# Scaling of the probabilities moved to ScalarE, with a new order of the copies in the attention turns

## What was changed

ScalarE, and no longer VectorE, multiplies the exponentials by the inverse row sum (`normalise`). Both engines' orders change with it: in the pair turns the transposes come one stage later, and the high and low parts of fetched tiles 0 and 1 come after both exponentials of the last pair's turn. In the last stage `normalise` is put between the copies.

```diff
--- before.py
+++ after.py
@@ -761,6 +761,11 @@
                                      bias=neg_shift[:, n % 2:n % 2 + 1],
                                      accum_out=row_sum[:, n % 2:n % 2 + 1]).then_inc(s_exp, 1)
 
+            def normalise(b, n):
+                act.wait_ge(s_inv, NT * b + n + 1)
+                nc.scalar.activation(prob[:, n % 2, :], prob[:, n % 2, :], ACT.Copy,
+                                     scale=row_inv[:, n % 2:n % 2 + 1]).then_inc(s_scaled, 1)
+
             def split_pt(b, n):
                 act.wait_ge(s_fetch, 16 * (NT * b + n + 1))
                 if at_start(b):
@@ -803,20 +808,26 @@
                         nc.scalar.activation(first_all(up_hi, chunk, half), by_half(ps[:, KC * half + chunk, :]),
                                              ACT.Identity, bias=u_bias[:, chunk:chunk + 1]).then_inc(s_u0hi, 1)
                 exponent(0, 0)
+                normalise(0, 0)
                 for n, name in enumerate(("S1", "S3", "S2", "S4")):
                     act.wait_ge(s_gsum, n + 1)
                     nc.scalar.activation(tv_hi[:, SUMS[name], :], g_raw(name), ACT.Copy).then_inc(s_gshi, 1)
                 for n in range(1, 4):
                     exponent(0, n)
+                    normalise(0, n)
                 split_pt(0, 0)
                 split_pt(0, 1)
                 exponent(0, 4)
+                normalise(0, 4)
                 split_pt(0, 2)
                 exponent(0, 5)
+                normalise(0, 5)
                 split_pt(0, 3)
                 exponent(0, 6)
+                normalise(0, 6)
                 split_pt(0, 4)
                 exponent(0, 7)
+                normalise(0, 7)
                 split_v(0, 0)
                 split_v(0, 1)
                 split_v(0, 2)
@@ -837,23 +848,28 @@
                 for p in range(1, PAIRS):
                     if p >= 2:
                         copy_s125(b, p - 1)
-                        if p >= 3:
-                            split_pt(b, 2 * p - 6)
+                        normalise(b, 2 * p - 4)
+                        normalise(b, 2 * p - 3)
                         copy_s1(b, p)
-                    if p >= 3:
-                        split_pt(b, 2 * p - 5)
                     copy_s12(b, p)
                     exponent(b, 2 * p - 2)
                     exponent(b, 2 * p - 1)
+                    if p >= 3:
+                        split_pt(b, 2 * p - 6)
+                        split_pt(b, 2 * p - 5)
                 copy_s125(b, PAIRS - 1)
+                normalise(b, 4)
+                normalise(b, 5)
                 split_pt(b, 2)
                 split_v(b, 0)
                 split_pt(b, 3)
                 exponent(b, NT - 2)
                 split_v(b, 1)
                 split_pt(b, 4)
+                normalise(b, NT - 2)
                 exponent(b, NT - 1)
                 split_v(b, 2)
+                normalise(b, NT - 1)
                 split_pt(b, 5)
                 split_v(b, 3)
                 split_v(b, 4)
@@ -1136,9 +1152,6 @@
 
                 dve.wait_ge(s_exp, NT * b + n + 1)
                 nc.vector.reciprocal(row_inv[:, n % 2:n % 2 + 1], row_sum[:, n % 2:n % 2 + 1]).then_inc(s_inv, 1)
-                dve.wait_ge(s_inv, NT * b + n + 1)
-                nc.vector.tensor_scalar(prob[:, n % 2, :], prob[:, n % 2, :], row_inv[:, n % 2:n % 2 + 1], None,
-                                        ALU.mult).then_inc(s_scaled, 1)
 
             def transpose_blocks(b, n):
                 if not (at_start(b) and n < 2):
@@ -1287,19 +1300,20 @@
                 u_stage(b)
                 for p in range(1, PAIRS):
                     e22(b, p - 1)
-                    if p >= 3:
-                        split_pt(b, 2 * p - 6)
                     e11(b, p)
+                    if p >= 2:
+                        transpose_blocks(b, 2 * p - 4)
                     e12(b, p - 1)
                     if p >= 2:
                         transpose_blocks(b, 2 * p - 3)
-                    if p >= 3:
-                        split_pt(b, 2 * p - 5)
                     e21(b, p - 1)
                     inverse(b, 2 * p - 2)
-                    transpose_blocks(b, 2 * p - 2)
                     inverse(b, 2 * p - 1)
+                    if p >= 3:
+                        split_pt(b, 2 * p - 6)
+                        split_pt(b, 2 * p - 5)
                 e22(b, PAIRS - 1)
+                transpose_blocks(b, 4)
                 split_pt(b, 2)
                 transpose_blocks(b, 5)
                 split_v(b, 0)
@@ -1308,8 +1322,8 @@
                 split_v(b, 1)
                 e21(b, PAIRS - 1)
                 inverse(b, 6)
+                split_pt(b, 4)
                 transpose_blocks(b, 6)
-                split_pt(b, 4)
                 inverse(b, 7)
                 split_v(b, 2)
                 transpose_blocks(b, 7)
```

## The computation

```python
xn = group_norm(x, gn_gamma, gn_beta)            # 32 groups
q, k, v = conv1x1(xn, wq, bq), conv1x1(xn, wk, bk), conv1x1(xn, wv, bv)   # (B, C, H*W) each
energy = jnp.einsum('bci,bcj->bij', q, k) * C ** (-0.5)
attn = jax.nn.softmax(energy, axis=-1)
out = jnp.einsum('bij,bcj->bci', attn, v).reshape(B, C, H, W)
return conv1x1(out, wp, bp) + x
```

## Where the time went without the edit

| | before |
|---|---|
| time, median of 3 (lowest to highest) | 2004.9 us (2004.87 to 2005.37) |
| profiled execution: time, span | 2005.57 us, 2003.8 us |
| granted TensorE clock, mean | 1.0 |
| busy PE / VectorE / ScalarE | 1998.1 / 1608.0 / 786.5 us |
| matmuls | 8766 |
| chain that ended last | PE 99% |
| ScalarE: exponential (L760), high part of a fetched tile (L770) | 1110, 1060 ns mean |
| ScalarE: copy of a V tile (L776), 128x512, one at 1077.27 us | 0.60 us |
| VectorE: scaling (L1140), one at 1084.87 us | 0.75 us |
| VectorE: transpose (L1147), low part of a fetched tile (L1153) | 1243, 1210 ns mean |
| transfers, issue to landing: spill part, fetch | 3.5, 3.8 us median |

### One profiled run, no edit

How to read it: one execution, slowest core, us unless ns; L and a number is a source line. 1 busy time by engine, 2 the same in 40 slices (tenths; PEclk the granted TensorE clock), 3 DMA queues, 4 the chain that set the end, 5 groups by cost and what they waited for, 6 DMA issues and landing times.

```text
span 2003.8 us, 26888 instructions
## 1 busy us (share of the span) xinstructions
PE 1998.1 (100%) x8766; PEld 1645.3 (82%) x8766; DVE 1608.0 (80%) x2844; ACT 786.5 (39%) x1208; POOL 20.8 (1%) x41
## 2 busy tenths in 40 slices
PE   9999999999999999999999999999999999999999
PEld 6888888888888888888888888888888888888887
DVE  7887888878888788787878888788887888878872
ACT  3234434344352443425334253443434434244340
POOL 0000000000000000000000000000000000000000
PEclk9999999999999999999999999999999999999999
DMA  4552634436254463534635445263443625446253
GB/s 168 165 192 106 213 123 150 164 126 223 94 173 139 145 217 120 151 137 149 207 110 175 151 136 187 105 220 115 150 164 123 222 97 167 144 142 219 80 152 100
DMA packets 182697, 306.58 MB, mean 153 GB/s; under 512 B 16784, under 2 KB 147856, under 8 KB 174480
## 3 DMA queue, kind: packets, MB, share of 16 engines
q1 hardware_dynamic: 181808, 304.17, 45.9%
q10 hardware_dynamic: 864, 2.10, 0.3%
HBM read 201.34 MB, written 104.86 MB: 153 GB/s over the span
## 4 chain that ended last, share of the span: by engine, by line
PE 99%; DMA 0%; DVE 0%; SPq 0%; ACT 0%; issue 0%
PE ps L430 33%; PE ps L431 33%; PE ps L432 33%; PE ps L685 1%; DMA w_q<-wq 0%; DVE blocks_in L1170 0%; DVE tv_lo L1340 0%; ACT tv_hi L880 0%; SPq L388 0%; SPq L386 0%
## 5 line engine op out<-in xcount | busy, mean ns | idle before, releaser
L430 PE MATMUL ps<-up_hi,tv_hi 128*128 128x512 f32 x1024 | 398.3, 389 | 0.0
L431 PE MATMUL ps<-up_lo,tv_hi 128*128 128x512 f32 x1024 | 398.3, 389 | 0.0
L432 PE MATMUL ps<-up_hi,tv_lo 128*128 128x512 f32 x1024 | 398.3, 389 | 0.0
L770 ACT ACTIVATE up_hi<-blocks_in 128x1024 fp32r<-128x1024 f32 x128 | 135.7, 1060 | 294.3 <-DMA blocks_in<-scratch 293.8
L430 PEld LDWEIGHTS ps<-up_hi,tv_hi 128*128 128x128 f32 x1024 | 192.2, 188 | 40.0
L432 PEld LDWEIGHTS ps<-up_hi,tv_lo 128*128 128x128 f32 x1024 | 192.2, 188 | 39.9
L431 PEld LDWEIGHTS ps<-up_lo,tv_hi 128*128 128x128 f32 x1024 | 192.2, 188 | 39.8
L790 ACT ACTIVATE tv_hi<-x_in 128x512 fp32r<-128x512 f32 x120 | 75.4, 633 | 316.7 <-DVE x_in L966 197.7
L430 PE MATMUL ps<-ms_hi,x_hi 128*128 128x512 f32 x512 | 199.2, 389 | 0.0
L431 PE MATMUL ps<-ms_lo,x_hi 128*128 128x512 f32 x512 | 199.2, 389 | 0.0
L432 PE MATMUL ps<-ms_hi,x_lo 128*128 128x512 f32 x512 | 199.2, 389 | 0.0
(11 more groups left out here) (172 smaller groups left out, 3369.6 us busy)
## 6 DMA issues: line engine op xcount, KB each, us to landing
scratch<-blocks_out SPq DMA_DIRECT2D x512, 128.0 KB, 3.5
blocks_in<-scratch SPq DMA_DIRECT2D x128, 512.0 KB, 3.8
x_in<-x SPq DMA_DIRECT2D x62, 512.0 KB, 5.3
res<-x SPq DMA_DIRECT2D x64, 256.0 KB, 4.0
blocks_in<-x SPq DMA_DIRECT2D x64, 256.0 KB, 3.7
out<-res SPq DMA_DIRECT2D x64, 256.0 KB, 2.7
out<-blocks_in SPq DMA_DIRECT2D x64, 256.0 KB, 2.6
ms_hi<-sum_parts SPq DMA_DIRECT2D x15, 1024.0 KB, 5.7
```

The source lines that it names most:

```text
L430: nc.tensor.matmul(acc, left_hi, right_hi, start=start, stop=False, skip_group_check=adds)
L431: nc.tensor.matmul(acc, left_hi, right_lo, start=False, stop=False, skip_group_check=adds)
L432: return nc.tensor.matmul(acc, left_lo, right_hi, start=False, stop=stop, skip_group_check=adds)
L770: nc.scalar.activation(pt_tile(up_hi, n), fetched(n), ACT.Copy).then_inc(s_pthi, 1)
```

## Expected

The prediction took TensorE to bound the kernel everywhere. A 3.5 us wait in each of fifteen images, 15 × 3.5 = 52 us, gave 2057 us, range 2030 to 2075, with 0.88 on slower.

## Measured

The edit cost 2.5% of the run time.

| | before | after |
|---|---|---|
| time, median | 2004.9 us | 2055.64 us (2055.03 to 2056.15, 5 runs) |
| ratio to before, 95% interval | | 1.0252 [1.0240, 1.0264] |
| span of the profiled execution | 2003.8 us | 2053.3 us |
| busy PE / VectorE / ScalarE | 1998.1 / 1608.0 / 786.5 us | 2020.8 / 1513.5 / 916.6 us |
| granted TensorE clock, mean | 1.0 | 0.999 |

What follows compares the result with a forecast made beforehand.

Steps and rivals of the forecast that it cites:

- TensorE bounds the kernel: Whole kernel: multiplications follow every 0.228 us (1998.1 us over 8766), so no gain beyond noise; only whether TensorE waits matters.
- Tile 0's low part: Last pair's turn: after exponential, high and low part, buffer 0 frees at 1076.9; fifth fetch near 1087.3, before 1081.81.
- The high part of tile 6 lands at 1102.5: Last stage: tile 6's fetch lands at 1102.5, V low parts end near 1106.4, TensorE needs them 1102.9: wait 3.5 us.
- the 1094.2 of the sum: Tile 6: after fetch at 1091.0, high part of tile 4, scaling and DVE's transpose (1.0, 1.0, 1.25) end near 1094.2.
- the 8.3 of the sum: Tile 6's round trip: spill and fetch forecast at 4.7 + 3.6 us, landing at 1102.5.
- The late last exponential: Last stage: exponential at 1092.8, before 1086.43, wanted complete at 1093.4; its effect contained in the 3.5 us wait.
- The copies for TensorE in the pair turns: Pair turns: copies for TensorE keep a few tenths of a microsecond of room.
- The rival: Transfers, meeting less traffic, bring the copies before TensorE wants them; time stays at 2005 us; chance of within 0.2%: 0.10.

## Afterwards

### Why the prediction was right, and the step that was not

The main cause: not the scaling on ScalarE, but the order that came with it. It makes the fetched tiles late, and the copies of V tiles 5 and 6, which TensorE needs, stand behind one of them on ScalarE, as they did before when the tile was early enough. TensorE waits about 3.4 us in each of the fifteen later images (50.7 us / 15). With the scaling put back on VectorE and the new order kept, the kernel still took 2060.37 us, of which 9.8 us in its profile come from a lower TensorE clock. With the scaling on ScalarE, tile 0's high and low parts put early and V tiles 5 and 6 copied ahead of fetched tile 6, it took 2006.18 us, a ratio to before of 1.0003 [0.9993, 1.0012].

Point by point, with the times of one later image of the changed kernel put beside the same image before (21.32 us taken off, so that the first of the eight V turns starts at 1074.35 in both):

- *TensorE bounds the kernel, so nothing can be gained and only new waits count.* Held. VectorE became 94.5 us less busy and no time was won.
- *Tile 0's low part follows the last pair's exponentials and holds the fetch buffer until 1076.9, so that the fifth fetch goes out near 1087.3 in place of 1081.81.* Held in its times: the third fetch went out at 1077.21 and the fifth at 1087.68. With tile 0's two parts alone put early, the kernel took 2024.72 us, so 30.9 of the 50.7 us were gone. The low part is not all of the lateness, though: the transposes of the even tiles moved by one stage too, and the third tile's spill went out 3.81 us ahead of V turn 0 where it went out 7.85 us ahead before. Before, the third fetch went out 3.16 us ahead of V turn 0 (1071.19 and 1074.35). In the changed kernel it went out 2.86 us behind it, and with tile 0 early 0.70 us behind it. So of 6.02 us of delay 2.16 us go with the low part, and the other 3.86 us stay while the spill is late. That tile's transpose is late mostly by the order: it ended 8.58 us ahead of V turn 0 before, 3.84 us ahead in the changed kernel, and 4.56 us ahead with the same order and the scaling on VectorE. This part of the lateness costs nothing by itself: with tile 0 early and the V copies ahead of fetched tile 6, the third fetch still went out 0.63 us behind V turn 0, and the kernel took 2006.18 us.
- *The high part of tile 6 lands at 1102.5, the low parts of V tiles 5 and 6 end near 1106.4, and TensorE, which wants the second at 1102.9, waits 3.5 us in all.* The mechanism held, and the times in part by luck. ScalarE began that high part at 1102.25, the output's step on V tile 6 began at 1106.31, and the loss was 3.4 us. On the way two misses cancelled: the transpose of tile 6 ended at 1095.20 for the 1094.2 of the sum, and its spill and fetch took 7.0 us (8.1 before) for the 8.3 of the sum. With V tiles 5 and 6 copied ahead of fetched tile 6, the kernel took 2029.86 us.
- *The late last exponential, whose PSUM banks V turn 6 reuses, is contained in that wait.* Held. V turn 6 waited 0.85 us in this image. With the scaling back on VectorE and the order kept, the last exponential had no scaling ahead of it: the waits for exponentials that the profile lists fell from 7.4 to 2.1 us, those for V tiles rose from 17.6 to 28.4 us, and nothing was won (2060.37 us). For the same reason the two mends add up to less than their parts: tile 0's parts early took away 30.9 us, the V copies ahead 25.8 us, both together 49.5 us.
- *The copies for TensorE in the pair turns keep a few tenths of a microsecond of room.* This step failed for one of them. The copy for the last pair's product, which ended 1.8 us before it was wanted in the kernel before (1075.28 for 1077.07), now came behind the high parts of tiles 0 and 1. It ended at 1077.30, where TensorE was ready at 1077.07; TensorE started at 1077.36, 0.29 us late, and lost 0.1 us more on the next matmul. Over the trace that is 5.9 us. The forecast did not miss by it, since a later wait took it in: the sum counted the loss from where TensorE would have been without any wait.

The rival, that transfers with less traffic run fast enough for the copies to be in time, didn't come about: a spill part took 3.3 us from issue to landing for 3.5 before and a fetch 3.6 for 3.8, and the queue still needed 5.13 and 5.34 us from the third fetch to the fourth and from there to the fifth. The 1.1 us that tile 6 won on its way were far too little.

### What to carry to other kernels

When work moves between engines, cost the new order and not the instruction: where engines run in program order, a short copy that the bound engine needs must not stand behind an instruction that waits for a transfer. In a chain of round trips through DRAM with two buffers, find which instruction frees the buffer: a delay there passes down the whole chain and comes out at the far end. And where matmuls overlap in the trace, measure waits by the distance of their starts, since the listed waits showed only half of the loss here and the other half stood as busy time.

### What the runs showed of the hardware

- A wait of TensorE costs a little more than the wait: the matmul after the first one started 0.33 us behind it (1116.29 to 1116.62) in place of 0.227 us, about 0.1 us at each of some 70 such places in the changed kernel.
- TensorE's clock fell behind some short waits and not behind others like them. In the kernel with the new order and the scaling on VectorE, the granted clock was 0.51 for 3.5 us behind waits of 1.20 and 0.94 us, which is the lower of the two levels (1.2 GHz). The same happened in seven of its fifteen later images; of the other eight, one had waits of 1.46 and 0.94 us and went on at 1.00. In the changed kernel it happened once, behind a single wait of 2.0 us in the last image, and not behind waits of 0.64 and 0.94 us in another. What decides is not shown.
- ScalarE's scaling by a column of factors took 1146 ns, its plain copy of the same tile 1058 ns, VectorE's scaling 0.75 us. The Trainium skill, page "ScalarE: Activation LUTs", section What ACT_TABLE_LOAD costs, gives about 280 ns + 0.833 ns a column for an activation with one such operand and 186 ns + 0.833 ns a column with none. For 1024 columns that makes estimates of 1133 and 1039 ns; the trace agrees within 20 ns.
